# Self attention's inner loop: turns into the bank of the sums, value products that wait, four more maxima ahead, and batch loops written out

## The chip, the cores and the metric

One core of a Trainium2 chip runs the whole program. The metric is the device time of one execution in microseconds (us). Engines in the profile: PE (matrix products), PEld (its weight loads), DVE (vector), ACT (scalar functions), POOL, SP (issues DMAs here).

## The reference, cut to what matters

Four batch elements of 1024 tokens x 256 features go through an expert block (L0), two transformer blocks (self attention, cross attention on 77 context rows, MLP) and a last cross attention. Everything is float32. What the change touches is self attention with 16 heads of 16 features, twice per batch element:

```
scores = jnp.einsum('bqhd,bkhd->bhqk', q, k) / np.sqrt(HD)
attn = jax.nn.softmax(scores, axis=-1)
out = jnp.einsum('bhqk,bkhd->bqhd', attn, v).reshape(B, Nq, D)
```

The softmax takes the row's maximum off before the exponential, as the reference's does.

## The kernel before, in words

**Loops.** Two hardware loops run over the four batch elements: first the experts, then the blocks (seven modules: L1sa, L1ca, L1mlp, L2sa, L2ca, L2mlp, L3ca). So self attention runs eight times. Every engine has its own program; `Marks` (line 73) counts what each engine adds to its semaphore, and each wait is written as "iteration times the loop's total plus this step's count", a value in a register.

**The order by hand.** `pass_schedule` (line 121) writes one list of steps, and every engine walks that list and issues its own part of each step, in that order. `self_attention` (line 143) writes the inner loop.

**A unit.** Heads come in four groups g of four; queries in two halves n of 512; keys in eight tiles kt of 128. One (g, n, kt) is a unit, 64 of them (u0 to u63), eight to a group and half. The steps are:

- `("S", g, n, kt, j)`: scores of one head, keys on partitions, 128x512 into one PSUM bank (PE); ACT takes the exponential into `probs` (line 1397), of which there are four buffers.
- `("PV", g, n, kt)`: value product of the four heads (PE, four column groups side by side), added into bank 7 over the eight kt. It comes two units after its scores. While maxima are still to be done it is split in two halves of 256 columns, `PVh` and `PV`.
- `("A", g, n, t, j)`: scores with queries on partitions, only to find each row's maximum: PE writes two banks, DVE reduces them (line 1716). There are 16 per (g, n), 128 in all. They run ahead of the units that need them: three per unit at first, then two.
- `("both", g, n)`: DVE joins the maxima of the two key halves (line 1725). `("M", g, n)`, the maxima's turn: PE transposes them (line 1061, four transposes into 4x512), ACT copies to `mrow` (line 1381), and SP writes them by two DMAs as one more row of `qs` (`stack_maxima`, line 628), from where the scores of (g, n) subtract them. The first scores of (g, n) wait for these DMAs.
- `("O", g, n)`: after the eighth value product ACT copies bank 7 to `ow` (line 1403). `("OT", g, n)`, the output's turn: PE transposes `ow` back to tokens (line 1112), DVE divides by the sum (lines 1741 and 1743, into `tok`).

**Banks.** PSUM has eight banks. `shared` (line 931) hands them out while maxima run: A two at a time from banks 0 to 3, so that two A are in flight; OT also two of these; S, M and V (the projection of values) one of banks 4 to 6; bank 7 holds the sums. Once all A are issued, everything takes any of banks 0 to 6. A step waits until the engine that reads the bank's last content has done so.

```
count = 2 if kind in ("A", "R", "OT") else 1
if TPH * GH <= asked[tag] < GROUPS * NH * TPH * GH:
    among = (0, 2) if count == 2 else (4, 5, 6)
```

Of the kernel before, what the change touches and what calls it, by code (L numbers as in the profile page):

```python
# [73 lines left out]
class Marks:  # L74
# [3 lines left out]
    def __init__(self, known=None):  # L78
        self.known, self.count, self.at, self.bank = known, {}, {}, {}
        self.start, self.total = {}, {}  # L80

    def add(self, sem, step=None, by=1):

        self.count[sem.name] = self.count.get(sem.name, 0) + by
        if step is not None:
            assert (sem.name, step) not in self.at, step
            self.at[sem.name, step] = self.count[sem.name]
        return by

    def open(self, loop):  # L90

        self.before = dict(self.count)
        for name, n in self.count.items():
            self.start.setdefault((loop, name), n)

    def close(self, loop):
        for name, n in self.count.items():
            body = n - self.before.get(name, 0)
            if body:
                self.total[loop, name] = body  # L100
                self.count[name] += (B - 1) * body

    def upto(self, loop, it, sem, steps):
# [4 lines left out]
        n = max([k.at[sem.name, step] for step in steps] or [k.start[loop, sem.name]])  # L108
        total = k.total.get((loop, sem.name), 0)
        return it * total + n if total else n  # L110

    def put(self, step, bank):
        self.bank[step] = bank

    def where(self, step):
        return 0 if self.known is None else self.known.bank[step]
# [7 lines left out]
def pass_schedule():  # L124
# [21 lines left out]
    def self_attention(tag, follow):  # L146
        maxima, turn = [], []
        for g in range(GROUPS):
            for n in range(NH):
# [4 lines left out]
                turn = [("both", g, n), ("M", g, n)]  # L154
# [27 lines left out]
        turn = None  # L182
        for u in range(end + lag):
            if u < end:
                put(tag, *[("S",) + units[u] + (j,) for j in range(2)])
            if u < 3:
                put(tag, ("V", u + 1))
            if turn is not None:
                put(tag, ("OT",) + turn)
                turn = None  # L190
            unit = units[u - lag] if u >= lag else None
            in_halves = unit is not None and unit[2] > 0 and taken < len(maxima)
            if unit is not None:
                put(tag, ("PVh" if in_halves else "PV",) + unit)
            if u < end:
                if in_halves:
                    more(lead + min(3 * (u + 1), 2 * (u + 1) + 4) - 1)
                put(tag, *[("S",) + units[u] + (j,) for j in range(2, GH)])
            if in_halves:
                put(tag, ("PV",) + unit)  # L200
# [1700 lines left out]
```

## Time and profile before

| what | value |
| --- | --- |
| median of three runs | 3842.86 us (3840.98 to 3849.9) |
| the profiled execution | 3843.73 us, span 3841.8 us |
| PE busy | 3485.2 us (91%) |
| ACT busy | 2354.1 us (61%) |
| DVE busy | 2221.3 us (58%) |
| granted TensorE clock, mean | 0.961 |

The profile counts an instruction as busy from its start to its end, so a busy PE may be a PE whose instructions lie behind each other in the pipe. Register and semaphore instructions are not counted. A time in brackets behind a row of the timeline is the engine's idle time before it and who ended it.

### The profile page before, as it was taken

Reading aid. Unit: us, or ns where it says so; the run is one execution under the profiler, and the core shown is the slowest. Engines: PE = TensorE matmul, PEld = TensorE weight load, DVE = VectorE, ACT = ScalarE, POOL = GpSimd, SP = SyncE. Lnnn points to the kernel's source line nnn. Section 1 sums busy time; section 2 is a strip of 40 time slices with the busy share of each in tenths; the row PEclk is TensorE's granted clock in tenths of the full one; section 3 lists DMA queues with packets and bytes.
Section 4 is the critical chain, followed back from the end, with each engine's and each line's share of the span. In section 5 each row is a group of like instructions: output and inputs, shape, how many; then the busy total and the mean of one; then the engine's idle time right before and its main releaser. Section 6 shows DMA issues by size and latency. Waiting matters only on the chain.

```text
span 3841.8 us, 70740 instructions
## 1 busy us (share of the span) xinstructions
PE 3485.2 (91%) x22481; PEld 2047.1 (53%) x22481; DVE 2221.3 (58%) x3509; ACT 2354.1 (61%) x4074; POOL 832.7 (22%) x546
## 2 busy tenths in 40 slices
PE   8999998998999888988998889989988899899988
PEld 6777765435644654446435644465446443564455
DVE  3324324875486547943875559536945487538654
ACT  2333334786577646874785558765875578657764
POOL 0322323003400511024003410051024100340051
PEclk8989989999999999999999999999999899999999
DMA  4001002000000001001000010000000100000000
GB/s 172 7 28 33 6 28 87 2 13 24 27 2 2 24 21 37 2 24 38 2 2 13 13 56 2 24 23 16 2 13 12 56 2 13 24 27 2 2 19 17
DMA packets 71606, 87.65 MB, mean 23 GB/s; under 512 B 11055, under 2 KB 60786, under 8 KB 71158
## 3 DMA queue, kind: packets, MB, share of 16 engines
q1 hardware_dynamic: 46310, 63.23, 5.0%
q10 hardware_dynamic: 24976, 20.15, 1.7%
q8 instruction: 201, 3.29, 0.4%
q14 instruction: 119, 0.97, 0.1%
HBM read 72.49 MB, written 9.56 MB: 21 GB/s over the span
## 4 chain that ended last, share of the span: by engine, by line
issue 70%; POOL 15%; PE 11%; DVE 3%; ACT 1%; POOLq 0%; DMA 0%; SPq 0%; DVEq 0%; ACTq 0%
PE ps L671 10%; POOL hidl L1785 3%; POOL hidl L1821 3%; POOL x L1812 2%; DVE ctxk L1665 2%; POOL ql L1839 1%; POOL hTl L1761 1%; POOL small L1754 1%; POOL W2l L1832 1%; POOL W2h L1830 1%; POOL W1h L1830 1%; POOL kl L1839 1%; PE ps L1112 1%; DVE ow L1731 0%; PE ps L978 0%
## 5 line engine op out<-in xcount | busy, mean ns | idle before, releaser
L1397 ACT ACTIVATE probs<-ps 128x512 f32<-128x512 f32 (+1 forms) x2176 | 1220.8, 636 | 281.4 <-PE ps L671 229.1
L1716 DVE TENSOR_REDUCE mxh<-ps 128x2 f32<-128x1024 f32 x1024 | 1213.5, 1221 | 173.9 <-PE ps L671 168.0
L671 PE MATMUL ps<-probs,v 128*32 128x256 f32 (+2 forms) x7616 | 727.5, 454 | 6.3 <-ACT probs L1397 6.3
L671 PE MATMUL ps<-ks,qs 64*128 64x512 f32 x2048 | 482.7, 481 | 56.6 <-DVE mxh L1716 46.2
L1754 POOL TENSOR_TENSOR small<-small 128x4 f32<-128x4 f32 x66 | 67.9, 1029 | 2059.2 <-DVE small L1442 2059.2
L671 PE MATMUL ps<-qs,ks 64*128 64x512 f32 x2048 | 463.1, 428 | 0.3
L671 PEld LDWEIGHTS ps<-ks,qs 64*128 64x128 f32 x2048 | 190.9, 184 | 422.0 <-DVE mxh L1716 196.8
L671 PEld LDWEIGHTS ps<-qs,ks 64*128 64x128 f32 x2048 | 256.5, 186 | 187.6 <-ACT probs L1397 135.1
L671 PEld LDWEIGHTS ps<-probs,v 128*32 128x32 f32 (+1 forms) x7616 | 150.2, 108 | 271.3 <-ACT probs L1397 205.0
L671 PE MATMUL ps<-hT,slot 128*128 128x512 f32 x448 | 237.6, 664 | 20.9 <-ACT hT L1179 8.2
L1713 DVE TENSOR_REDUCE mx<-ps 128x4 f32<-128x312 f32 x384 | 166.0, 478 | 137.8 <-PE ps L671 135.3
L1365 ACT ACTIVATE qs<-ps,cols 128x512 fp32r<-128x512 f32 x288 | 180.6, 690 | 94.2 <-PE ps L671 93.8
L671 PE MATMUL ps<-slot,hT 128*128 128x256 f32 x896 | 218.6, 389 | 9.4 <-ACT hT L1408 9.4
L1785 POOL TENSOR_TENSOR hidl<-hid,hidh 128x512 fp32r<-128x512 f32 x96 | 127.3, 1328 | 355.4 <-ACT hid L1272 355.2
L1682 DVE TENSOR_TENSOR x<-x,ps 128x512 f32<-128x512 f32 x80 | 55.0, 688 | 253.5 <-PE ps L671 253.5
L671 PEld LDWEIGHTS ps<-slot,hT 128*128 128x128 f32 x896 | 164.5, 191 | 58.9 <-issue 24.0
L1741 DVE RECIPROCAL rc<-ps 128x16 f32<-128x16 f32 x160 | 41.1, 257 | 263.3 <-PE ps L1112 263.3
L1112 PE MATMUL ps<-ident,ow 128*128 128x128 f32 x640 | 104.0, 285 | 77.5 <-ACT ow L1403 43.8
L1269 ACT ACTIVATE hidh<-ps,cols 128x512 fp32r<-128x512 f32 x96 | 66.3, 691 | 162.1 <-PE ps L671 162.1
L1821 POOL TENSOR_TENSOR hidl<-hid,hidh 128x512 fp32r<-128x512 f32 x128 | 162.0, 1292 | 8.3 <-ACT hid L1415 5.9
L1839 POOL TENSOR_TENSOR ql<-whole,qh 128x512 fp32r<-128x512 f32 x80 | 101.8, 1272 | 272.9 <-ACT whole L1350 272.9
L978 PE MATMUL ps<-ident,tok 128*128 128x128 f32 x448 | 78.4, 313 | 85.1 <-DVE tok L1448 69.8
(218 smaller groups left out, 6033.2 us busy)
## 6 DMA issues: line engine op xcount, KB each, us to landing
slot<-in_L_w SPq DMA_DIRECT2D x8, 1024.0 KB, 9.8
slot<-in_L_fc_w SPq DMA_DIRECT2D x8, 1024.0 KB, 5.2
xin<-in_x ACTq DMA_DIRECT2D x5, 1024.0 KB, 5.9
x_after_block<-x ACTq DMA_DIRECT2D x20, 256.0 KB, 2.3
xin<-x_after_block SPq DMA_DIRECT2D x5, 1024.0 KB, 5.5
ew<-in_L_e_w SPq DMA_DIRECT2D x6, 768.0 KB, 14.3
x<-in_x ACTq DMA_DIRECT2D x4, 1024.0 KB, 7.2
out<-x ACTq DMA_DIRECT2D x16, 256.0 KB, 2.3
```

The lines of the kernel that those rows point to most:

```text
L671: return pe.matmul(out, lhsT, rhs, start=start, stop=stop)
L978: ins = pe.transpose(ps[:, b, i * P:(i + 1) * P], tok[:, t, c * P:(c + 1) * P], ident[:])
L1112: ins = pe.transpose(ps[:, a, i * P:(i + 1) * P], ow[:, o:o + P], ident[:])
L1365: ins = act.activation(qs[:, pair, n * HALF:(n + 1) * HALF], ps[:, b, :], ACT.Identity, bias=qs_rows)
L1397: ins = act.activation(dst, src, ACT.Exp, scale=SCALE)
L1665: dve.tensor_scalar(ctxk[:], ctxk[:], mvc[:, 0:1], rstdc[:], ALU.subtract, ALU.mult).then_inc(dve_done, M.add(dve_done, "ctxn"))
L1713: dve.tensor_reduce(mx[:, z, t, j0:j0 + GH], ps[:, a, 0:GH * SP_].rearrange("p (j s) -> p j s", s=SP_), AX.X, ALU.max, negate=True).then_i ...
L1716: dve.tensor_reduce(mxh[:, z, t, j // 2, j % 2, :], ps[:, a:a + 2, :], AX.X, ALU.max, negate=True).then_inc(dve_done, M.add(dve_done, name))
L1754: pool.tensor_tensor(rstd[:, tt], ve[:, tt], nhalf[:, tt], ALU.pow).then_inc(pool_done, M.add(pool_done, (tag, "rstd", h)))
L1785: pool.tensor_tensor(hidl0[:, (E * n + e) % 2, m % 4, :], hid0[:, m % 4, :], hidh0[:, (E * n + e) % 2, m % 4, :].bitcast(F32), ALU.subtrac ...
L1821: pool.tensor_tensor(hidl[:, n, m, :], hid[:, n, m, :], hidh[:, n, m, :].bitcast(F32), ALU.subtract).then_inc(pool_done, M.add(pool_done, ...
L1839: pool.tensor_tensor(lo[:, c, part], whole[:, whole_of(name)[0], 0:kn], hi[:, c, part].bitcast(F32), ALU.subtract).then_inc(pool_done, M.a ...
```

## The change: what it does

1. **Output's turn.** While maxima run, OT goes into bank 7, half a unit later: O is at the group's end, then come two scores, an A, two scores, and OT. DVE reads it from bank 7.
2. **Maxima's turn.** For the groups g over 0 M goes into bank 7 too, in the unit after OT (u%8 = 3), so it waits for DVE to have read OT. It is now one transpose of 128x16 into 16x128, one ACT copy of 16x128, and four DMAs (line 646 after) in place of two.
3. **Value products wait.** Bank 7 is taken by OT and M for one and a half units; the value products of the next group pile up and are caught up whole (512 columns): one in u%8 = 3, two in u%8 = 4.
4. **Four more maxima ahead.** Three A per unit for the first eight units instead of four, so the last A is issued in u49 instead of u51; and from the first unit on, A are spread between the scores of a unit.
5. **Loops written out.** `Fori` is replaced by a Python loop over `M.passes`: four copies of the code, every wait on a constant. No register arithmetic and no branches are left in either loop.

```diff
-            with pe.Fori(0, B) as it:
+            for it in M.passes("blocks"):
...
-                turn = [("both", g, n), ("M", g, n)]
+                turn = [("both", g, n)] + [("M", g, n)] * (g == 0)
...
+            upto = lead + min(3 * (u + 1), 2 * (u + 1) + 8)
+            if u >= lag:
+                waiting.append(units[u - lag])
+            busy = taken < len(maxima)
+            held = turn is not None and busy
+            halves_of = waiting[0] if waiting and len(waiting) == 1 and not held and busy and waiting[0][2] else None
+            if turn is not None and not held:
+                put(tag, ("OT",) + turn)
...
+            if rows_of:
+                put(tag, ("M",) + rows_of[0])
+            if rows_of:
+                pass
+            elif halves_of:
+                put(tag, ("PVh",) + halves_of)
+            elif waiting and not held:
+                put(tag, ("PV",) + waiting.pop(0))
             if u < end:
-                if in_halves:
-                    more(lead + min(3 * (u + 1), 2 * (u + 1) + 4) - 1)
+                if busy:
+                    more(upto - 1)
                 put(tag, *[("S",) + units[u] + (j,) for j in range(2, GH)])
+            if held:
+                put(tag, ("OT",) + turn)
+            elif waiting:
+                put(tag, ("PV",) + waiting.pop(0))
...
             if u < end:
-                more(lead + min(3 * (u + 1), 2 * (u + 1) + 4))
+                more(upto)
...
-                        for e in range(2):
+                            for j in range(GH):
+                                sp.dma_start(qs[stacked(j % 2, MAXROW, MAXROW + 1), 2 * g + j // 2, n * HALF:(n + 1) * HALF].bitcast(F32),
+                                             mrow[TPH * j:TPH * (j + 1), z * HALF:z * HALF + P]
...
-                        count = 2 if kind in ("A", "R", "OT") else 1
+                        count = 2 if kind == "A" else 1
...
-                        a, banks = small()
+                        a, banks = small() if cross or g == 0 or asked[tag] == GROUPS * NH * TPH * GH else (7, (7,))
...
+                            ins = pe.transpose(ps[0:TPH * GH, a, 0:P], mx[:, z, 0, :], ident[:])
...
-                        a, banks = small()
+                        a, banks = small() if cross or asked[tag] == GROUPS * NH * TPH * GH else (7, (7,))
...
-                        act.activation(mrow[0:w, z * HALF:(z + 1) * HALF], ps[0:w, M.where(name), :], ACT.Copy
+                        k, m = (w, HALF) if cross else (TPH * GH, P)
+                        act.activation(mrow[0:k, z * HALF:z * HALF + m], ps[0:k, M.where(name), 0:m], ACT.Copy
```

**PE at a group's end, before** (u10 and half of u11 of the first self attention; `ks,qs` is an A, `qs,ks` a score, `probs,v` a value product, `ident,ow` the output's turn):

```order
L671 MATMUL ps<-qs,ks 128x512
L1108 REGISTER_ALU
L1109 REGISTER_ALU
L1112 MATMUL ps<-ident,ow 128x128 x4
L671 MATMUL ps<-probs,v 32x512 x4
L1073 REGISTER_ALU
L671 MATMUL ps<-qs,ks 128x512
L1073 REGISTER_ALU
L671 MATMUL ps<-qs,ks 128x512
L1041 REGISTER_ALU
L671 MATMUL ps<-ks,qs 128x512 x2
```

**The same place after** (u10 to u12; `ident,mx` is the maxima's turn; lines are numbered 17 to 19 higher):

```order
L688 MATMUL ps<-qs,ks 128x512 x2
L1131 MATMUL ps<-ident,ow 128x128 x4
L688 MATMUL ps<-ks,qs 128x512 x2
L688 MATMUL ps<-qs,ks 128x512 x2
L1080 MATMUL ps<-ident,mx 16x128
L688 MATMUL ps<-ks,qs 128x512 x2
L688 MATMUL ps<-qs,ks 128x512 x2
L688 MATMUL ps<-probs,v 32x512 x4
L688 MATMUL ps<-ks,qs 128x512 x2
L688 MATMUL ps<-qs,ks 128x512 x2
L688 MATMUL ps<-probs,v 32x512 x4
```

The output's turn has moved behind an A and the second pair of scores; no value product stands between it and the maxima's turn; two whole ones follow where halves stood; the register steps are gone.

**PE at the last maxima, before** (u51 and u52):

```order
L671 MATMUL ps<-probs,v 32x256 x4
L1041 REGISTER_ALU
L671 MATMUL ps<-ks,qs 128x512 x2
L1057 REGISTER_ALU
L1059 REGISTER_ALU
L1061 MATMUL ps<-ident,mx 4x128 x4
L1074 REGISTER_ALU
L671 MATMUL ps<-qs,ks 128x512 x2
L671 MATMUL ps<-probs,v 32x512 x4
```

**After** (end of u49 to u51):

```order
L688 MATMUL ps<-ks,qs 128x512 x2
L688 MATMUL ps<-qs,ks 128x512 x2
L1131 MATMUL ps<-ident,ow 128x128 x4
L688 MATMUL ps<-probs,v 32x512 x4
L688 MATMUL ps<-qs,ks 128x512 x4
L1080 MATMUL ps<-ident,mx 16x128
L688 MATMUL ps<-qs,ks 128x512 x2
L688 MATMUL ps<-probs,v 32x512 x4
```

The maxima's turn stood right behind the last A; now six scores, an output's turn and a value product lie between them.

## Rows read from the trace of the kernel before

**Rows 1.** The page: busy us and share; the reductions' group (busy, mean ns, idle).

```profile
PE 3485.2 (91%) x22481; PEld 2047.1 (53%) x22481; DVE 2221.3 (58%) x3509; ACT 2354.1 (61%) x4074; POOL 832.7 (22%) x546
...
L1716 DVE TENSOR_REDUCE mxh<-ps 128x2 f32<-128x1024 f32 x1024 | 1213.5, 1221 | 173.9 <-PE ps L671 168.0
```

**Rows 2.** Stretches: length, busy of PE, PEld, DVE, ACT, POOL, clock, DMA share, GB/s.

```profile
693.13:712.25 19.12, 15.46 (x93) 9.03 (x96) 13.78 (x13) 10.29 (x20) 0.00 (x0) 1.00 0.00 1
712.25:722.84 10.59, 10.59 (x104) 4.49 (x107) 9.79 (x11) 9.16 (x18) 0.00 (x0) 1.00 0.01 2
725.31:747.15 21.84, 21.33 (x196) 9.07 (x199) 19.81 (x20) 18.15 (x34) 0.00 (x0) 1.00 0.01 3
834.47:849.61 15.14, 13.01 (x92) 4.78 (x92) 8.92 (x10) 9.45 (x19) 0.00 (x0) 0.89 0.04 8
2434.05:2447.68 13.63, 11.52 (x92) 4.40 (x91) 8.92 (x10) 9.32 (x19) 0.00 (x0) 1.00 0.01 2
849.61:855.34 5.73, 5.73 (x44) 1.84 (x40) 0.00 (x0) 5.73 (x13) 0.00 (x0) 1.00 0.50 168
```

**Rows 3.** Timeline of PE in an undisturbed unit, u15: start, us, engine, line, operation.

```profile
743.08 0.40 PE L671 MATMUL ps<-qs,ks 64*128 64x512 f32 x2
743.40 0.64 PE L671 MATMUL ps<-probs,v 128*32 128x256 f32 x8
743.97 0.51 PE L671 MATMUL ps<-ks,qs 64*128 64x512 f32 x2
744.31 0.40 PE L671 MATMUL ps<-qs,ks 64*128 64x512 f32 x2
744.64 0.64 PE L671 MATMUL ps<-probs,v 128*32 128x256 f32 x8
```

**Rows 4.** Timeline of PE at the output's turn, u10.

```profile
727.35 0.40 PE L671 MATMUL ps<-qs,ks 64*128 64x512 f32 x2
728.25 0.65 PE L1112 MATMUL ps<-ident,ow 128*128 128x128 f32 x4 [0.51 <-ACT ow L1403]
728.84 1.06 PE L671 MATMUL ps<-probs,v 128*32 128x512 f32 x8
729.83 0.50 PE L671 MATMUL ps<-qs,ks 64*128 64x512 f32 x2
```

**Rows 5.** Timelines of ACT and of DVE around it.

```profile
726.55 1.09 ACT L1397 ACTIVATE probs<-ps 128x512 f32<-128x512 f32 x2
727.52 0.61 ACT L1403 ACTIVATE ow<-ps 128x512 f32<-128x512 f32 x1
728.00 1.11 ACT L1397 ACTIVATE probs<-ps 128x512 f32<-128x512 f32 x2
...
728.94 0.26 DVE L1741 RECIPROCAL rc<-ps 128x16 f32<-128x16 f32 x1 [0.17 <-PE ps L1112]
729.24 0.42 DVE L1743 TENSOR_TENSOR tok<-ps,rc 128x256 f32<-128x256 f32 x1
730.61 4.62 DVE L1716 TENSOR_REDUCE mxh<-ps 128x2 f32<-128x1024 f32 x4 [0.94 <-PE ps L671]
```

**Rows 6.** Timelines of PE and ACT at the maxima's turn, u13 and u14.

```profile
738.68 0.60 PE L1061 MATMUL ps<-ident,mx 128*4 128x128 f32 x4
739.21 0.51 PE L671 MATMUL ps<-qs,ks 64*128 64x512 f32 x2
...
739.40 0.59 ACT L1381 ACTIVATE mrow<-ps 4x512 f32<-4x512 f32 x1 [0.52 <-PE ps L1061]
```

**Rows 7.** Timeline of PE at the last maxima, u51.

```profile
842.51 0.50 PE L671 MATMUL ps<-ks,qs 64*128 64x512 f32 x2
844.64 0.67 PE L1061 MATMUL ps<-ident,mx 128*4 128x128 f32 x4 [1.63 <-DVE mx L1725]
```

**Rows 8.** Timelines of SP before, and of PE in, the first unit u0.

```profile
689.99 1.33 SPq L628 DMA_DIRECT2D qs<-mrow  x2
...
692.63 0.69 PE L671 MATMUL ps<-qs,ks 64*128 64x512 f32 x2
693.25 1.99 PE L671 MATMUL ps<-slot,hT 128*128 128x256 f32 x8
695.17 0.50 PE L671 MATMUL ps<-qs,ks 64*128 64x512 f32 x2
```

**Rows 9.** Timeline of DVE where one pass of the blocks ends and the next begins.

```profile
1435.21 0.69 DVE L1682 TENSOR_TENSOR x<-x,ps 128x512 f32<-128x512 f32 x1 [1.04 <-PE ps L671]
1438.37 1.41 DVE L1432 BATCH_NORM_STATS2 small<-xin 128x6 f32<-128x256 f32 x4 [2.47 <-issue]
```

More of the change, by code:

```diff
@@ L79, in __init__ @@
         self.known, self.count, self.at, self.bank = known, {}, {}, {}
-        self.start, self.total = {}, {}
+        self.start, self.now = {}, None
     def add(self, sem, step=None, by=1):
@@ L85, in add, with passes @@
         if step is not None:
-            assert (sem.name, step) not in self.at, step
-            self.at[sem.name, step] = self.count[sem.name]
-        return by
[L90 to L101, printed above, removed]
+            assert (sem.name, self.now, step) not in self.at, step
+            self.at[sem.name, self.now, step] = self.count[sem.name]
+        return by
+    def passes(self, loop):
+        for it in range(B):
+            self.now = (loop, it)
+            for name, n in self.count.items():
+                self.start.setdefault((loop, it, name), n)
+            yield it
+        self.now = None
     def upto(self, loop, it, sem, steps):
@@ L107, in upto @@
         k = self.known
-        n = max([k.at[sem.name, step] for step in steps] or [k.start[loop, sem.name]])
-        total = k.total.get((loop, sem.name), 0)
-        return it * total + n if total else n
+        if not steps:
+            return k.start[loop, it, sem.name]
+        return max(k.at[sem.name, (loop, it) if (sem.name, (loop, it), step) in k.at else None, step] for step in steps)
     def put(self, step, bank):
-        self.bank[step] = bank
+        self.bank[self.now, step] = bank
     def where(self, step):
-        return 0 if self.known is None else self.known.bank[step]
+        return 0 if self.known is None else self.known.bank[self.now, step]
 MODULES = [("L1sa", "self"), ("L1ca", "cross"), ("L1mlp", "mlp"), ("L2sa", "self"), ("L2ca", "cross"), ("L2mlp", "mlp"),
@@ new lines, in self_attention @@
+            if turn is not None and not held:
+                put(tag, ("OT",) + turn)
+            rows_of = [m[1:] for m in maxima if m[0] == "both"][2 * u // NT // 2 + 1:][:1] if u % NT == 3 and u > NT else []
+            if rows_of:
+                assert ("both",) + rows_of[0] in maxima[:taken], (u, rows_of)
+                put(tag, ("M",) + rows_of[0])
[5 more added lines that the diff above has]
+                put(tag, ("PV",) + waiting.pop(0))
@@ new lines, in self_attention @@
+            if u < end:
+                if busy:
+                    more(upto - 1)
+                put(tag, *[("S",) + units[u] + (j,) for j in range(2, GH)])
+            if held:
+                put(tag, ("OT",) + turn)
+            elif waiting:
+                put(tag, ("PV",) + waiting.pop(0))
+                if u >= end:
+                    while waiting:
+                        put(tag, ("PV",) + waiting.pop(0))
+            turn = units[u - lag][:2] if u >= lag and units[u - lag][2] == NT - 1 else None
@@ L207, in self_attention @@
+            if turn is not None:
+                assert not waiting
+                put(tag, ("O",) + turn)
+            if u < end:
+                more(upto)
             if u == end - 6:
@@ L1629, in _ @@
             dve.memset(v[:], 1.0)
-            M.open("blocks")
-            with dve.Fori(0, B) as it:
+            for it in M.passes("blocks"):
                 def upto(sem, *steps):
@@ L1772, in _ @@
                 split_tokens(before, "pre", hTl0, n)
-            M.open("experts")
-            with pool.Fori(0, B) as it:
+            for it in M.passes("experts"):
                 def upto(sem, *steps):
@@ L1788, in _ @@
                     split_tokens(upto, "ln0", hTl0, n)
-            M.close("experts")
-            M.open("blocks")
-            with pool.Fori(0, B) as it:
+            for it in M.passes("blocks"):
                 def upto(sem, *steps):
```

66 lines of the change are left out of this document (23 added, 43 removed).

## The prediction

> **What bounds the kernel now.** I read the page first: PE is busy for 91% of the span, with ACT and DVE near 60% [rows 1]. A share over the whole span hides which engine is last in which stage, so I went to the stage that is changed: self attention, eight times a program. I cut one into stretches [rows 2] and looked at PE's order in a quiet unit [rows 3] and in the disturbed ones [rows 4 to 8].
>
> In a quiet half unit PE never waits: scores to value product 0.32 us (743.40 - 743.08), value product to maxima product A 0.57, A to scores 0.34, together 1.23, so 2.46 for a unit [rows 3]. DVE is just behind: four reductions in a row take 4.62 us, so one starts 1.13 after the other if its data lies ready ((4.62 - 1.22) / 3 [rows 5], one of them lasting 1.22 [rows 1]); two per unit are 2.26. ACT starts an exponential every 0.48 (727.52 - 726.55 for two) [rows 5], 1.91 a unit; once no A are left that is the pace: 5.73 for three units [rows 2]. So PE is the bound while maxima run, DVE close to it, and ACT the bound afterwards.
>
> Eight units would take 19.7 at PE's pace (8 x 2.46) but take 21.84 [rows 2]: the two turns cost 2.1. **Output's turn:** after the scores at 727.35 PE waits for ACT's copy and turns only at 728.25, then has a whole value product (1.0 to the next scores) before the next A; DVE stands idle for 0.94 [rows 4, 5]. **Maxima's turn:** four transposes hold PE for 0.53, and the copy (0.59) takes a slot of ACT and one of the three banks through which the scores rotate [rows 6].
>
> **The change, part by part.** I work with one self attention, in units, then times eight.
>
> *The start.* The first scores wait for two DMAs on the first maxima row: issued in 1.33 us from 689.99, scores at 692.63 [rows 8]. Now there are four: two more issues, 1.33 later. Against that stand one transpose in place of four (0.53 less about 0.2 for a single one with its change of mode, 0.33 saved) and a smaller copy; nothing shows a 16x128 copy, so I bound it by zero and by the old 0.59 and take half, 0.3. Net +0.7 (bounds +0.4 to +1.0). SP has nothing else to do there, so the longer queue holds up no one else.
>
> *Units u0 to u3* take 19.12 [rows 2]. Each of the first three holds a projection of values, 1.92 on PE (695.17 - 693.25) [rows 8], during which DVE runs dry. The second pair of scores (0.34) now goes behind two A, so DVE gets its data that much earlier; the third A still waits for DVE. I take -0.34 three times, -1.0 (bounds -3.0, if DVE never runs dry, to 0).
>
> *Units u4 to u7* take 10.59 with eight A [rows 2]. Now they hold twelve, and DVE becomes the bound: 12 x 1.13 = 13.6, so +3.0. This is the price of the four A ahead (bounds +2.0 and +4.0, a fifth of a unit either way).
>
> *Groups' ends, u9 to u48, five times eight units.* Let zero be u9's first scores. At PE's pace u10 begins at 2.47, and ACT's copy of the sums keeps its slot, so the first exponential of u10 starts at 3.1 and ends at 3.7. A at 2.7, third score at 2.9; the fourth needs the bank of u10's first score and waits to 3.8, since no value product now fills that time (0.6 of wait). Output's turn 4.1 to 4.7, with nothing left to wait for; A at 4.7, scores of u11 at 5.0. Now M: it waits for DVE. DVE has the reduction of u9's last A from 2.7, the joining, the reduction of u10's first A from 4.0 to 5.2, then the division by the sums, which ends 0.7 later (729.66 - 728.94 [rows 5]) at 5.9. So M stands from 5.35 to 5.95 (0.6 of wait). **What is queued behind it on PE** is the A that DVE needs next and the second scores; DVE meanwhile reduces the A of 4.7 until 7.1, so it doesn't run dry. M itself 0.2, A, scores 6.5, value product at 6.8 (ACT's copy of M is through by then), whole, 1.0; A, then u12 with two whole value products in place of halves: 0.32 + 1.0 + 0.34 twice. u13 begins at 11.5. Four quiet units follow, 9.86. Sum 21.37 against 21.84: **-0.47 for each end, -2.35 for five**. That is small because the two waits on PE are replaced by two others, 0.6 each. Bounds: without these waits the work on PE is 20.1, -1.7 for each; with DVE one reduction later when the output's turn comes, +0.7 (below, rival 1). The exponentials have four buffers: the first one of u12 needs the value product that ends at about 7.9 and starts at 8.6, so the wait of the value products doesn't reach ACT.
>
> *The end, u49 to u52.* M stands behind the last A, and PE waits 1.63 for DVE [rows 7]; in 15.14 us DVE gets 10 instructions, and in six of the eight self attentions the clock falls to half behind it (0.89 mean over the first stretch shown), in two it doesn't (the second, 13.63) [rows 2]; mean 14.7. Now M is two units behind its last A and waits for nothing. u49 takes 2.7 as before; u50 has the output's turn as it was (its second pair of scores 2.48 behind the first, as 729.83 - 727.35 [rows 4]), and from there ACT is the bound: six exponentials and M's copy to the end of u51, 5.6 for the two units; u52 1.91. Sum 10.2, so **-4.5** (bounds -3.4, where the clock didn't fall, to -5.5). It is the largest term.
>
> *Loops written out.* At the end of a pass DVE adds at 1435.21 for 0.69 and goes on at 1438.37, 2.47 idle with no one to wait for [rows 9]; the normalisation that heads the next pass hangs on it, and PE waits for that. Three ends of a pass: **-7.4** (bounds -5 and, as PE's own idle time and its slow clock there may shrink too, -12). The Trainium skill (Advanced Engine Details and Errata, Control Flow Timing) has a compare-and-branch at about 0.11 us; by that alone the three would give 0.3 and my total would be 7 us higher. The row decides here. The register steps ahead of the waits go too; PE is ahead of them in the quiet unit, so I count nothing, and at most 0.1 behind each of three waits in a group's end (-12 in all).
>
> **Sum.** Per self attention 0.7 - 1.0 + 3.0 - 2.35 - 4.5 = -4.2; eight times, -33.2; loops -7.4; together -40.6. The profiled execution took 3843.7, 0.9 over the median shown, so 3803 from it and 3802 from the median. I say **3802**.
>
> **Rivals.**
>
> 1. *The maxima's turn becomes the new long wait (slower).* M waits for DVE's read of the output's turn, and PE is in order behind it. If DVE comes to that turn with more reductions queued than I took, each adds 1.13 to M's wait, 40 times (five ends in eight self attentions). For it: DVE's pace is within 10% of PE's, so it may carry a backlog. Against: in the quiet unit a reduction starts as soon as its data is there. The change breaks even at one more reduction (40.6 / 40 = 1.0 us), at 3802 + 45 = 3847; with two it is 3892.
> 2. *The group's end runs at PE's work.* If M and the fourth score find their data ready (the register steps gone, DVE early), 1.27 falls away 40 times: 3751. For it: two waits of 0.6 are worked out, not seen. Against: each follows from ACT's or DVE's order.
> 3. *The turns only move the loss.* An end of a group costs what it did (0 instead of -0.47): 3821.
> 4. *The last maxima's wait is taken up behind it*, since ACT's tail has waits of its own: the -4.5 becomes -2, 3822.
>
> **Chances.** Forecast, 3785 to 3818: 0.5. Rival 2: 0.15. Rivals 3 and 4, or both in part (3819 to 3835): 0.18. Rival 1 at break-even, no change: 0.1; slower: 0.07. What a measurement of this kernel can tell from no change is about 0.2%, 7.7 us. The range takes in rival 2 at one end and stops short of break-even at the other: 3751 to 3838. Faster 0.83, same 0.1, slower 0.07.
>
> **What would show it.** Right: eight units between two groups' ends take about 21.4; PE's longest waits there are M on DVE's division and a score on an exponential; u4 to u7 about 13.6; u49 to u52 about 10.2 at full clock; no 2.4 of idle DVE where a pass begins. Wrong: the eight units at over 22.4, or PE waiting over 1.5 us at M (rival 1); 20.3 or less (rival 2); the scores of u0 more than a microsecond later than now against the first A.

## The result, and the profile after

The changed kernel takes **3819.78 us** (median of five, 3809.51 to 3820.81) against 3840.98 for the kernel before beside it: ratio **0.9942, interval 0.9924 to 0.996**. That is 21 us less, about half of the 40.6 forecast. The time lies inside the outer range (3751 to 3838), but above the forecast's own band (3785 to 3818, chance 0.5): it fell into the band of rivals 3 and 4 or both in part (3819 to 3835, chance 0.18). The profiled execution took 3815.07. It lies 4.7 under its median, and the one of before 2.8 over its own, so the two traces differ by 28.7, of which 21 stand in the medians.

The page's busy times and the reductions' group after (answers to [rows 1]):

```profile
PE 3439.1 (90%) x21585; PEld 2001.6 (52%) x21585; DVE 2225.0 (58%) x3509; ACT 2322.2 (61%) x4071; POOL 830.3 (22%) x546
...
L1728 DVE TENSOR_REDUCE mxh<-ps 128x2 f32<-128x1024 f32 x1024 | 1225.1, 1220 | 140.5 <-PE ps L688 135.9
```

The stretches of the first self attention after, columns as in [rows 2]: u0 to u3, u4 to u7, eight units from u9, u49 to u52, u53 to u57, and u58.

```profile
688.77:706.84 18.07, 14.68 (x93) 8.61 (x96) 13.09 (x12) 10.47 (x19) 0.00 (x0) 1.00 0.00 1
706.84:720.63 13.79, 12.15 (x109) 5.32 (x112) 13.76 (x14) 8.95 (x18) 0.00 (x0) 1.00 0.01 2
723.09:744.56 21.47, 20.66 (x177) 8.21 (x181) 20.09 (x20) 17.78 (x35) 0.00 (x0) 1.00 0.01 2
830.45:840.37 9.92, 9.91 (x75) 3.25 (x75) 4.24 (x6) 8.57 (x18) 0.00 (x0) 1.00 0.02 3
840.37:850.38 10.01, 7.99 (x52) 2.56 (x52) 0.00 (x0) 10.01 (x22) 0.00 (x0) 1.00 0.36 105
850.38:856.36 5.98, 5.56 (x32) 2.31 (x32) 0.68 (x2) 3.46 (x7) 0.00 (x0) 0.72 0.01 3
```

And the last two of these stretches in the kernel before:

```profile
849.61:859.64 10.03, 8.03 (x56) 2.50 (x52) 0.00 (x0) 10.03 (x23) 0.00 (x0) 1.00 0.30 98
859.64:864.31 4.67, 4.22 (x32) 1.96 (x32) 0.68 (x2) 3.49 (x8) 0.00 (x0) 1.00 0.00 0
```

The first four came out about as forecast. The sixth was not looked at in the forecast: u58 takes 5.98 where it took 4.67, with the clock granted at half (1.2 in place of 2.4 GHz) for part of it, 0.72 on the mean. Differences between the two traces: in the third column the mean of the eight self attentions, measured from exponential to exponential; in the fourth the sum over the program:

| part | forecast | measured | in the traces |
| --- | --- | --- | --- |
| start, first reduction to first exponential | +0.7 | +0.55 | +4.4 |
| u0 to u3 | -1.0 | -0.92 | |
| u4 to u7 | +3.0 | +2.92 | |
| eight units with a group's end, mean of five | -0.47 | -0.33 | |
| u49 to u52 | -4.5 | -4.82 | |
| u58 to u63 | 0 | +1.17 | |
| all units u0 to u63, eight times | -38.8 | | -26.5 |
| behind the attentions, with the ends of a pass | -7.4 | | -1.3 |
| ahead of the first attention | 0 | | -5.1 |

At a group's end PE after (answers to [rows 4]):

```profile
725.79 0.40 PE L688 MATMUL ps<-qs,ks 64*128 64x512 f32 x1
726.44 0.50 PE L688 MATMUL ps<-qs,ks 64*128 64x512 f32 x1 [0.26 <-ACT probs L1413]
726.88 0.65 PE L1131 MATMUL ps<-ident,ow 128*128 128x128 f32 x4
727.46 0.50 PE L688 MATMUL ps<-ks,qs 64*128 64x512 f32 x2
727.80 0.39 PE L688 MATMUL ps<-qs,ks 64*128 64x512 f32 x2
728.74 0.27 PE L1080 MATMUL ps<-ident,mx 128*16 128x128 f32 x1 [0.55 <-DVE tok L1755]
```

The wait of 0.51 at the output's turn is gone; a score that waits for an exponential (0.26, forecast 0.6) and the maxima's turn that waits for the division (0.55, forecast 0.6) stand in its place. Over the program, PE's list of waits (who waits for whom, us, times, longest) says the same, first after:

```profile
PE ps L1080 <- DVE tok L1755: 22.9, 40, 0.9
PE ps L1131 <- ACT ow L1419: 19.5, 8, 2.4
PE ps L688 <- ACT probs L1413: 16.9, 48, 0.8
...
PE ps L1080 <- DVE mx L1737: 3.4, 8, 0.4
```

then before:

```profile
PE ps L1112 <- ACT ow L1403: 43.8, 56, 2.5
PE ps L1061 <- DVE mx L1725: 16.8, 16, 1.7
PE ps L671 <- ACT probs L1397: 7.8, 12, 0.8
```

68.4 us became 62.7. The wait for the copy of the sums shrank to its eight long ones, one in each attention; that of the maxima's turn for its maxima went from 16.8 to 3.4; the turn's wait for the division is new, 40 times, and scores wait for exponentials twice as long.

### The profile page after: what moved, and what is told of

Its sections match the earlier page's. It is cut to its first block, busy times and chain, and to the rows that moved or that the text cites. A ratio compares the mean times of both kernels' runs of the same rounds, so it can differ in the third digit from the quotient of the medians.

```text
span 3813.3 us, 57938 instructions
## 1 busy us (share of the span) xinstructions
PE 3439.1 (90%) x21585; PEld 2001.6 (52%) x21585; DVE 2225.0 (58%) x3509; ACT 2322.2 (61%) x4071; POOL 830.3 (22%) x546
## 4 chain that ended last, share of the span: by engine, by line
PE 59%; DVE 29%; ACT 8%; issue 2%; POOL 1%; DMA 0%; SPq 0%; ACTq 0%; DVEq 0%; POOLq 0%
PE ps L688 55%; DVE mxh L1728 20%; ACT probs L1413 4%; PE ps L1131 2%; DVE ctxk L1677 2%; DVE ow L1743 1%; PE ps L994 1%; DVE tok L1463 1%; DVE small L1447 1%; DVE x L1694 1%; DVE mx L1725 1%; ACT qs L1380 1%; POOL small L1765 1%; DVE tok L1755 1%; PE ps L1140 1%
## 5 line engine op out<-in xcount | busy, mean ns | idle before, releaser
L688 PE MATMUL ps<-probs,v 128*32 128x256 f32 (+2 forms) x6912 | 709.3, 482 | 6.3 <-ACT probs L1413 6.3
L688 PE MATMUL ps<-ks,qs 64*128 64x512 f32 x2048 | 504.2, 493 | 70.0 <-DVE mxh L1728 49.6
L688 PE MATMUL ps<-qs,ks 64*128 64x512 f32 x2048 | 443.4, 413 | 14.7 <-ACT probs L1413 10.6
L688 PEld LDWEIGHTS ps<-qs,ks 64*128 64x128 f32 x2048 | 242.2, 185 | 148.9 <-ACT probs L1413 115.3
L688 PEld LDWEIGHTS ps<-probs,v 128*32 128x32 f32 (+1 forms) x6912 | 136.5, 108 | 266.4 <-ACT probs L1413 162.9
L1753 DVE RECIPROCAL rc<-ps 128x16 f32<-128x16 f32 x160 | 40.6, 254 | 255.2 <-PE ps L1131 255.2
```

What stands on the lines that cost most here:

```text
L688: return pe.matmul(out, lhsT, rhs, start=start, stop=stop)
```

## The experiments

Every ratio is to the kernel before, measured beside each group of kernels. Where "units", "starts" and "behind" stand, they are sums over the eight attentions in the trace: from an attention's first exponential to the end of its last, from its first reduction to its first exponential, and from its last exponential to the next attention's first reduction (or to the end). They are 1477.2, 224.4 and 1474.4 before, 1450.7, 228.8 and 1473.1 after.

### Loops: put back, and alone

```diff
-            for it in M.passes("blocks"):
+            M.open("blocks")
+            with pe.Fori(0, B) as it:
```

(on every engine and in both loops, with the counting that belongs to it)

> The changed kernel with one part undone: the passes are hardware loops again; order of the units, banks and forms of the turns stay as changed. The forecast's theory (a pass boundary costs 2.47 us of idle DVE, three of them 7.4, and PE waits for it): PE stands idle some 7.4 us at each of three boundaries again, where the changed kernel shows 5.05, and the time is 7 us over the changed kernel, a ratio to before of 0.996. Rival A (the loops written out also brought the 5 us by which the first self attention begins earlier): 12 us, ratio 0.9975, with the first maxima reduction near 666 us in place of 661. Rival B (the loops written out give nothing in the sum, since other modules take it back): the time of the changed kernel within 2 us, ratio 0.994 to 0.995.

**3821.63 us, ratio 0.9935 (0.9915 to 0.9955).** The other way round, the kernel before with its loops written out and nothing else:

```diff
-            M.open("blocks")
-            with pe.Fori(0, B) as it:
+            for it in M.passes("blocks"):
```

> The kernel before with one part of the change: its passes are written out, order of the units, banks and turns stay as before. The forecast's theory: 7.4 us less than before, ratio 0.998; PE's idle time at each of three pass boundaries falls from 7.5 to 5.0. Rival A (the earlier begin of the first self attention comes with it): 12 us less, 0.9968, first maxima reduction near 661 us. Rival B: no difference, 0.9995 to 1.0005. If this and the kernel with the loops put back agree, parts add up: their gains should sum to the 21 us of the whole change.

**3837.40 us, ratio 0.9993 (0.9976 to 1.0011).** PE at the first pass boundary, in the kernel before:

```profile
1442.74 2.30 PE L978 MATMUL ps<-ident,tok 128*128 128x128 f32 x8 [7.56 <-DVE tok L1448]
```

with the loops put back into the changed kernel:

```profile
1423.94 2.30 PE L1001 MATMUL ps<-ident,tok 128*128 128x128 f32 x8 [7.47 <-DVE tok L1475]
```

and with only the loops written out:

```profile
1433.08 2.21 PE L971 MATMUL ps<-ident,tok 128*128 128x128 f32 x8 [5.05 <-DVE tok L1436]
```

The step itself is as forecast, 2.5 us of PE's idle time at a boundary, and DVE in the changed kernel goes on without a gap where [rows 9] had 2.47:

```profile
1427.38 0.69 DVE L1694 TENSOR_TENSOR x<-x,ps 128x512 f32<-128x512 f32 x1 [1.04 <-PE ps L688]
1427.99 1.40 DVE L1447 BATCH_NORM_STATS2 small<-xin 128x6 f32<-128x256 f32 x4
```

But neither run shows 7.4 us in the time. With loops alone the units grew from 1477.2 to 1483.6: half clock now followed both the wait at u51 or u52 and the one at u57 or u58 in all eight attentions, 326 us of half clock in the program in place of 302 (counted from the granted clock in the traces). Its u49 to u52 and its u58:

```profile
822.72:837.54 14.82, 12.49 (x88) 4.61 (x92) 8.94 (x10) 9.31 (x19) 0.00 (x0) 0.88 0.06 11
847.78:853.74 5.96, 5.58 (x32) 2.32 (x32) 0.68 (x2) 3.42 (x7) 0.00 (x0) 0.72 0.00 0
```

With the loops put back, the part behind the attentions grew by 5.1 and units and starts shrank by 3.7. That is rival B in both runs; the interval of the second also holds the 0.998 of the forecast's theory. The earlier begin of the first attention does not hang on the loops either: its first reduction came at 650 us with the loops put back and at 655 with them written out, where it came at 666 before and at 661 after.

### A group's end: what holds the maxima's turn

```diff
-            if rows_of:
-                put(tag, ("M",) + rows_of[0])
...
                 if busy:
                     more(upto - 1)
+                if rows_of:
+                    put(tag, ("M",) + rows_of[0])
                 put(tag, *[("S",) + units[u] + (j,) for j in range(2, GH)])
```

> The changed kernel with the maxima's turn put one place later: behind the maxima product A that follows it, ahead of the second pair of scores. In the changed kernel's quiet group's end PE waits 0.55 us at that turn (728.19 to 728.74), and A stands behind it. Theory (the wait for DVE's read of the output's turn is what is left of a group's end, as the forecast worked out): A (0.34 on PE) then lies inside the wait, five ends in eight self attentions give 0.33 x 40 = 13 us less than the changed kernel, and eight units between ends take 21.1 in place of 21.47; ratio 0.991. Rival (DVE sets the pace at the end of a group, so PE's wait is only slack): no difference, eight units at 21.4 to 21.5, ratio 0.994. Second rival (the second pair of scores, now behind A and M, holds up ACT): slower, eight units at 21.8.

**3817.40 us, 0.9921 (0.9903 to 0.994)**: not to be told from the change. Eight units took 21.42. That is what the first rival expected, but not for its reason (DVE's pace). PE there:

```profile
733.92 0.50 PE L688 MATMUL ps<-ks,qs 64*128 64x512 f32 x2
734.55 0.27 PE L1080 MATMUL ps<-ident,mx 128*16 128x128 f32 x1
734.75 0.51 PE L688 MATMUL ps<-qs,ks 64*128 64x512 f32 x2
735.38 1.07 PE L688 MATMUL ps<-probs,v 128*32 128x512 f32 x8
```

The A did move into the wait. The turn starts when it did (2.98 us behind the first exponential of u10; 2.96 after the change), its copy by ACT ends at 735.24, and the value product, which needs the same bank 7, begins at 735.38. Bank 7 carries a chain, and PE meets it one step later. So the turn was taken out of that bank:

```diff
-                        a, banks = small() if cross or g == 0 or asked[tag] == GROUPS * NH * TPH * GH else (7, (7,))
+                        a, banks = small()
```

> The changed kernel with one choice undone: the maxima's turn of every group goes to one of the three banks of the scores, at the same place on PE. In the changed kernel bank 7 carries a chain at a group's end: ACT's copy of the sums, the output's turn, DVE's division by the sums (done 728.59), the maxima's turn (728.74, PE waited 0.55), its copy by ACT (done 729.45), the next value product (729.60). Putting the turn behind the next product moved that wait to the value product and saved nothing. Theory (this chain through one bank is what is left of a group's end): without the maxima's turn in it PE's 0.55 goes, u11 falls from 3.15 to about 2.6, eight units from 21.47 to 20.9, and 0.55 x 40 = 22 us less than the changed kernel, ratio 0.988 to 0.989. Rival A (DVE, which reduces every 1.2 us there, sets the end): eight units 21.3 to 21.5, ratio 0.994. Rival B (the turn takes a bank from the scores, and the wait comes back as a score that waits for an exponential, as before the change): eight units 21.5 to 21.9, ratio 0.994 to 0.998.

**3798.83 us, 0.9911 (0.9891 to 0.9932)**; eight units took 21.66, not 20.9. The same place:

```profile
716.35 0.40 PE L688 MATMUL ps<-qs,ks 64*128 64x512 f32 x2
716.67 0.28 PE L1080 MATMUL ps<-ident,mx 128*16 128x128 f32 x1
716.88 0.50 PE L688 MATMUL ps<-ks,qs 64*128 64x512 f32 x2
717.43 0.98 PE L688 MATMUL ps<-qs,ks 64*128 64x512 f32 x2
```

My theory falls: the turn no longer waits, but the pair of scores behind it now takes 0.98, since the turn has one of their three banks and each score waits for an exponential (that of 717.27 ends at 717.86, the second score begins at 717.92). That is rival B in the units, 21.66 against 21.47, though not in the ratio, for which it expected 0.994 or more. The interval touches the change's, so the time may be lower, but not by the units at a group's end: in the profiled execution half clock followed the wait at u57 or u58 in two attentions of eight, and the stretch ahead of the first attention was 11 us shorter. Both are clock, and come back below.

### The maxima's own place, and eight ahead

```diff
-                turn = [("both", g, n)] + [("M", g, n)] * (g == 0)
+                turn = [("both", g, n), ("M", g, n)]
...
-            upto = lead + min(3 * (u + 1), 2 * (u + 1) + 8)
+            upto = lead + min(3 * (u + 1), 2 * (u + 1) + 4)
...
+            rows_of = []
...
-                        a, banks = small() if cross or g == 0 or asked[tag] == GROUPS * NH * TPH * GH else (7, (7,))
+                        a, banks = small()
```

> The changed kernel with the maxima's turn back in the list of the maxima (ahead of the next group's products, in a bank of the scores) and four maxima ahead in place of eight; the output's turn in the bank of the sums, the waiting value products, the single transpose and the loops written out stay. The forecast's theory: u4 to u7 take 10.6 us again in place of 13.7, u49 to u52 14.7 in place of 9.9 (PE waits 1.6 for DVE at the last maxima), so 1.8 more in each of eight, 15 us more than the changed kernel, ratio 0.998; eight units between ends 21.4 to 21.8. Rival (the shorter chain at a group's end does most of the work): eight units under 21.2 and a ratio of 0.994 or less in spite of the wait at the end.

**3820.41 us, 0.9941 (0.9921 to 0.9961)**, the changed kernel's ratio: not the 0.998 of the theory, and without the rival's shorter group's end (under 21.2). Its u4 to u7, eight units, and u49 to u52:

```profile
711.74:722.04 10.30, 10.30 (x101) 4.27 (x104) 9.84 (x11) 8.96 (x17) 0.00 (x0) 1.00 0.01 2
724.51:745.97 21.46, 21.01 (x185) 8.48 (x188) 19.89 (x20) 17.92 (x34) 0.00 (x0) 1.00 0.01 2
831.86:845.14 13.28, 11.12 (x81) 3.85 (x80) 8.93 (x10) 9.11 (x18) 0.00 (x0) 1.00 0.01 2
```

A group's end costs the same 21.46 without the maxima's own place, so what the change wins there comes from what this kernel keeps: the output's turn in bank 7, the value products that wait, the single transpose. These were not taken apart. And the largest term of my sum, u49 to u52, is a trade: own place and eight ahead win 3.6 there (13.51 against 9.92, means) and pay 3.4 in u4 to u7 (10.32 against 13.70). The rest of the fall from 14.74 came without them. Then eight ahead alone, the third line of that diff taken back:

```diff
-            upto = lead + min(3 * (u + 1), 2 * (u + 1) + 4)
+            upto = lead + min(3 * (u + 1), 2 * (u + 1) + 8)
```

> As the run before it, but with eight maxima ahead. Theory (eight ahead alone don't move the last maxima's turn off the end, since it still stands right behind the last product it needs, only with fewer products left elsewhere): u4 to u7 13.7 us, u49 to u52 9.9 to 12, the wait of 1.6 now somewhere in u48 to u50 while ACT still has scores; ratio 0.994 to 0.997. Rival (eight ahead are what removes the loss at the end, wherever the turn stands): u49 to u52 at 9.9 and eight units at 21.5 or less, ratio 0.993.

**3835.10 us, 0.9987 (0.9972 to 1.0001)**: slower than the changed kernel and than the run before it, and than both theory and rival expected. The price in u4 to u7 stays, and the wait at the last maxima stays too, only earlier (it ends 3.9 us behind u49's first exponential in place of 10.2); half clock begins in u50 in all eight, and u49 to u52 take 12.78 on the mean. They and PE at the turn, in the first attention:

```profile
836.54:849.40 12.86, 11.16 (x75) 3.50 (x77) 4.32 (x6) 8.81 (x19) 0.00 (x0) 0.87 0.27 84
```

```profile
840.44 0.27 PE L1080 MATMUL ps<-ident,mx 128*16 128x128 f32 x1 [1.70 <-DVE mx L1737]
```

So eight ahead without the own place loses, and both together give about what neither gives. The own place alone was not run.

### The half clock at u58

PE at the output's turn of the last but one group, after:

```profile
847.73 0.64 PE L688 MATMUL ps<-qs,ks 64*128 64x512 f32 x2
850.80 1.12 PE L1131 MATMUL ps<-ident,ow 128*128 128x128 f32 x4 [2.44 <-ACT ow L1419]
```

and before:

```profile
857.01 0.63 PE L671 MATMUL ps<-qs,ks 64*128 64x512 f32 x2
860.09 0.66 PE L1112 MATMUL ps<-ident,ow 128*128 128x128 f32 x4 [2.45 <-ACT ow L1403]
```

The wait is the same, 2.44 and 2.45. Behind it four transposes take 0.66 at full clock and 1.12 at half. Before, half clock began in u57 or u58 in one attention of eight and in u51 in six; after, in u57 or u58 in seven and in u51 in none. The test leaves the wait and takes away the idleness:

```diff
+                        if not cross and NH * g + n == GROUPS * NH - 2:
+                            pe.wait_ge(act_done, upto(act_done, *act_was))
+                            r = stacked(0, 0, STACK)
+                            for _ in range(8):
+                                mm(ps[:, a, :], ks[r, GH * (GROUPS - 1) // 2, 0:P], qs[r, GH * (GROUPS - 1) // 2, HALF:2 * HALF])
                         pe.wait_ge(act_done, upto(act_done, *[(tag, "O", g, n)] * (not cross), *act_was))
```

> The changed kernel with eight extra score products in the wait of 2.4 us ahead of the output's turn in u58, written into the bank that the turn then overwrites whole: 8 x 0.24 = 1.95 us of work that nothing reads, once in each self attention. In the changed kernel that wait is followed by half clock in seven of eight self attentions (in the kernel before in one or two of eight, the half clock lying at u51 there), and u58 takes 5.95 us. Theory (PE's idleness at this wait is what brings the half clock, and the half clock is where part of the forecast's gain went): half clock at u57 and u58 disappears, u58 falls to 4.7 (as before, at full clock), 1.2 less in eight, 9 us less than the changed kernel, ratio 0.992. Rival A (the half clock answers to something earlier, as the low share of PE since u50): half clock stays in most of the eight, u58 at 6 or above, ratio 0.994 to 0.997. Rival B (it moves on to the next wait of the tail or of the next module): u58 falls, the stage behind grows by as much, ratio 0.994.

**3805.18 us, 0.9914 (0.9887 to 0.994).** No half clock in u49 to u63 in any of the eight attentions; u53 to u57 and u58 of the first:

```profile
829.44:839.47 10.03, 10.03 (x60) 3.96 (x60) 0.00 (x0) 10.03 (x22) 0.00 (x0) 1.00 0.32 105
839.47:844.10 4.63, 4.28 (x33) 1.96 (x32) 0.68 (x2) 3.44 (x8) 0.00 (x0) 1.00 0.00 0
```

PE is busy for all of the 10.03 where it was for 7.99, and u58 falls to 4.63. Units 1441.6, 9.1 less than the change. The theory holds: without the idleness ahead of the turn no half clock comes there. In the time the interval still touches the change's.

Can the wait go in another way? First the output's turn held behind the second scores there too:

```diff
-            held = turn is not None and busy
+            held = turn is not None
```

> The changed kernel with the output's turn held behind the second pair of scores also in the last two groups, where no maxima products are left (units u50 and u58). In the changed kernel PE waits there from 848.36 to 850.80 for ACT's copy of the sums, the clock is granted at half right behind it, ACT stands idle from 851.73 to 854.25, and u58 takes 5.95 us where it took 4.78 before. Theory (PE's one long wait in front of the turn brings the low clock and starves ACT): u58 falls to 2.5 to 4.8, so 1.2 to 3.4 less in each of eight, 9 to 27 us less than the changed kernel, ratio 0.987 to 0.992. Rival (ACT's own work bounds the tail, and the pair of scores held the bank the turn needs, so the wait only moves behind the scores): u58 within 0.3 of 5.95, ratio 0.994.

**3816.08 us, 0.9921 (0.9899 to 0.9942).** u58 fell to 4.79, as the theory said, but the wait only moved behind the scores, as the rival said: u59 rose from 3.21 to 6.00, with twice the half clock (6.8 us, in seven attentions of eight). Units 1460.8, ten more than the change; starts and the part behind ten less. Then, beside that, what follows one unit later:

```diff
-            if u == end - 6:
+            if u == end - 5:
                 put(tag, *[("aT", 0, c) for c in range(KC)])
-            elif u in (end - 5, end - 4):
-                put(tag, ("o", u - end + 5))
-            elif u == end - 3:
+            elif u in (end - 4, end - 3):
+                put(tag, ("o", u - end + 4))
+            elif u == end - 2:
                 put(follow, ("N", 0))
```

> The kernel with the output's turn held in the last two groups, and beside that the turn of the attention's result, the output projections and the next normalisation one unit later (from u59 on). With the turn held alone u58 fell from 5.95 to 4.79 us, but u59 rose from 3.21 to 6.00: eight transposes of the result stood ahead of u59's scores on PE and waited for DVE's division (857.07 to 857.97), and the clock was granted at half over u58 and u59. Theory (what starves ACT is the order on PE behind the turn): with u59's scores and a value product ahead of those transposes, u58 to u60 fall from 14.6 us to 9 to 11, some 4 less in each of eight, 30 us less than the changed kernel, ratio 0.985 to 0.988. Rival (PE has a fixed amount of work behind the group's end, and what is put later is paid at the end of the attention or at half clock): u58 to u63 together with the stage behind them within 1 us of the changed kernel's, ratio 0.991 to 0.995.

**3793.25 us, 0.9878 (0.986 to 0.9896): faster than both kernels**, its interval clear of the change's. But not where I looked: u58 to u60 fell to 11.0, as the theory said, and u61 to u63 took it back, so that u58 to u63 take 19.28 (change 19.37), units 1449.6. The profiled execution, the slowest of the five, shows 7.7 less behind the attentions and 3.4 less in the starts, with 130 us of half clock in these two parts in place of 163. Why the clock holds better there stays open. Then the later steps alone:

```diff
-            held = turn is not None
+            held = turn is not None and busy
```

> The changed kernel with the second half of the faster run's edit alone: the turn of the attention's result, the output projections and the next normalisation one unit later, the output's turn left where the change has it. Both edits together gave a ratio of 0.988, the held turn alone 0.992, against 0.994 for the change. Theory (what counts is that scores and a value product stand ahead of the eight transposes on PE, so ACT has work): most of the gain, ratio 0.988 to 0.990, u58 and u59 together under 8 us in place of 9.16. Rival (the two edits work only together, since with the turn ahead of the second scores ACT starves from there on): ratio 0.993 to 0.995, u58 still 5 to 6.

**3813.47 us, 0.9938 (0.9918 to 0.9957)**: the rival in the ratio. In the trace it isn't so clear: u58 and u59 together take 7.91, as the theory said, units 1449.0, and from the first reduction on the profiled execution takes 3142.6 us, where that with both edits takes 3140.4 and that of the change 3152.6. That the edits work only together is therefore not shown. Next, with both edits, five extra products in what is left of the wait:

```diff
+                            for _ in range(5):
+                                mm(ps[:, a, :], ks[r, GH * (GROUPS - 1) // 2, 0:P], qs[r, GH * (GROUPS - 1) // 2, HALF:2 * HALF])
```

> The fastest kernel so far (turn held, result's turn and projections one unit later) with five extra score products, 5 x 0.24 = 1.2 us, in the wait of 1.46 that is left ahead of the output's turn in u58 (854.71 to 856.17), written into the bank that the turn overwrites whole. In that kernel half clock still follows in all eight self attentions, at u57 to u59. Theory (idleness at this wait brings the half clock): it disappears from u57 to u59 in most of the eight; u59 falls from 5.37 to 3.5 to 4.5, some 1 to 1.7 us in eight, 8 to 14 us less, ratio 0.984 to 0.986. Rival (the half clock answers to the whole tail, or the extra products delay the turn): ratio 0.987 to 0.990.

**3782.52 us, 0.9859 (0.9835 to 0.9882)**, the lowest of all, though not to be told from the kernel without the products. The ratio is the theory's, its reason is not: u59 fell only to 4.75, and half clock still began in u58 in six of eight, for 3.4 us each; so the wait just ahead of the turn isn't the whole of it in this order, and I did not find what else. At last the eight products with only the later steps:

```diff
-            if u == end - 6:
+            if u == end - 5:
...
+                            for _ in range(8):
```

> The changed kernel with the eight extra score products in the wait of u58 (which took the half clock away in all eight self attentions, 1441.6 us of units in place of 1450.7) and the turn of the attention's result, projections and next normalisation one unit later; the output's turn not held. Theory (the two edits add up, since the one saves half clock and the other gives ACT scores ahead of the transposes): no half clock at u57 to u59, u58 to u63 17.5 or less in place of 17.95 with the filling alone, ratio 0.985 to 0.988, as fast as the kernel with the held turn and five products (0.986). Rival (PE has a fixed amount of work there at full clock, so the later projection only pays where the clock is low): u58 to u63 at 17.8 to 18.2, ratio 0.990 to 0.992, as with the filling alone.

**3791.25 us, 0.9884 (0.9863 to 0.9905).** No half clock from u49 on, and units of 1438.2, the lowest. But u58 to u63 take 17.68 on the mean, between the theory's 17.5 and the rival's 17.8, and the ratio lies just above what the theory said. u58 to u62 of the first attention after the change, with eight products, and with both:

```profile
850.38:867.58 17.20, 16.78 (x98) 7.26 (x98) 5.49 (x18) 11.67 (x24) 1.02 (x1) 0.90 0.00 1
```

```profile
839.47:855.30 15.83, 15.48 (x99) 6.90 (x98) 5.49 (x18) 11.65 (x23) 1.02 (x1) 1.00 0.01 1
```

```profile
855.92:871.53 15.61, 15.27 (x97) 6.81 (x96) 4.11 (x14) 11.72 (x23) 0.65 (x1) 1.00 0.01 1
```

## Why the prediction was right, and where its sum was not

- **The start, u0 to u3, u4 to u7, u49 to u52** were right to within a third of a microsecond each. The method, DVE's pace of 1.13 where maxima are dense and ACT's of 0.48 where none are left, carries over.
- **The groups' ends** were right in kind, with two waits in place of two others, but each won less: -0.33 for -0.47, in all -13.1 for -18.8. The waits were shorter than worked out (0.81 together for 1.2), and PE was busy for 20.66 of the eight units where I took 20.1; where that half microsecond lies stays open. Rival 1 (the turn a long wait) did not come: its longest wait was 0.9. Rival 2 (PE's work alone) did not either, and the runs say why: the turn sits either in bank 7 behind the division or among the scores' three banks, and both places cost within 0.2 us of the same.
- **u58 was the step that failed.** I stopped at u52 and counted u53 to u63 at nothing, since the change left their order alone. The wait of 2.45 before the output's turn was there before, in seven attentions of eight with full clock behind it; after the change half clock begins there in seven of eight: +1.17 in each attention on the mean, 9.4 of the 40.6. The kernel before showed the price in its fifth attention, where none came at u51: half clock began in u58, which took 5.52. Rival 4 described such a thing, with ACT's tail as its reason and 2.5 as its size; the reason was PE's clock, and filling the idle time took it back. Why half clock comes there so much more often after the change stays open. It may have moved there from u51, but that isn't shown: with only the loops written out it followed both waits in all eight, and with the maxima's turn in a score's bank, where none came at u51, it followed the wait at u58 in two of eight.
- **The loops' term was mis-sized in the time**: -7.4 became -1.3 in the part behind the attentions. The idle time of PE fell by 2.5 at each boundary, as the row said, and other stretches took it back: from the last exponential of the second self attention to ACT's first write of the MLP's hidden layer, with the cross attention of the second block (L2ca) between them, it took 83.25 us before and 86.15 after in the first pass, 83.26 and 86.14 in the last, with half clock in L2ca where the kernel before had none in these two passes. The loops don't bring it: with them put back it is there in all four passes. By the Trainium skill (Advanced Engine Details and Errata, Control Flow Timing) a compare-and-branch costs about 0.11 us, so by an estimate from that the three boundaries would have given 0.3 us. The traces show more at the boundary itself (2.5 us each); in the time, the runs cannot tell the two apart.
- **The sum**, from the traces: -40.6, +9.4 at u58, +6.1 behind the attentions, +2.9 in the other units (+5.7 at the groups' ends, -2.6 at u49 to u52, little in the rest), -1.2 at the starts, -5.1 ahead of the first attention: -28.5, where the two profiled executions differ by 28.7. The -5.1 are mostly luck. Ahead of the first attention the change only writes out the loop of the experts, where PE's wait at each of three ends of a pass went from 4.34 to 4.24; most of the rest goes with the clock (113 us of half clock there became 106, see the last section).

I also called u49 to u52 the largest term. It was, but the runs show that most of it is a trade with the four maxima ahead, at +2.9: own place and eight ahead together are worth next to nothing. What does the work is in the rest of the change, the output's turn in bank 7, the waiting value products, the spread A and the smaller maxima's turn; which of them, no run separates.

## What to carry to other kernels

When a change removes one of PE's waits in a stage, go on to the waits that stay, and read at every place of the trace where they come, not at the first alone, what the clock did behind each: the wait of 2.45 at u58 had full clock behind it in seven attentions and showed its price in one. A reordering that moves work out of one end of a loop and into the other should be costed as one term. And where a step waits in one bank's chain, look at who shares the other banks before moving it: it may only wait in their rotation instead.

## What the runs showed of the hardware that was not expected

**Half clock follows PE's idleness, but not every time.** The same wait of 2.4 us was followed by half clock in seven of eight attentions after the change and in one of eight before it, with the same order of work from u53 on; in all eight with only the loops written out, and in two of eight with the maxima's turn in a score's bank. With work in the wait it was none of eight. What decides, when PE is idle, stays open.

**Executions differ by the clock, already ahead of the attentions.** The stretch up to the first reduction, first in the kernel before, then after, then with the maxima's turn in the scores' bank:

```profile
0.00:665.79 665.79, 618.48 (x3008) 465.63 (x3009) 231.69 (x534) 224.23 (x392) 171.42 (x137) 0.92 0.16 52
```

```profile
0.00:660.72 660.72, 613.39 (x3008) 461.72 (x3008) 231.63 (x533) 222.27 (x391) 169.08 (x137) 0.92 0.16 53
```

```profile
0.00:649.29 649.29, 602.08 (x3008) 455.91 (x3008) 237.69 (x533) 221.31 (x391) 170.43 (x137) 0.94 0.17 54
```

The 3008 matrix products are the same, and the third kernel ends them 16.5 us earlier than the first and 11.4 earlier than the second, whose code is the same up to there; half clock was granted for 113, 106 and 82 us of it. Over the six executions of one kernel the time goes with the mean clock: with the eight products in u58 two executions took 3788 and 3789 us at 0.970, two 3803 and 3807 at 0.964, and two 3814 and 3818 at 0.961. Two profiles may therefore lie 15 us or more apart by this alone, and a part's price has to be read in its own stretch, as the table above does.
